# Room for the value rows, first splits, mask rows and a table load between projections and attention in an adaLN-FFN kernel

## The chip, the cores and the metric

One core of one Trainium2 chip runs the whole program. The metric is device time in microseconds (us), median of several executions; the rows of the profile come from one profiled execution. PE is TensorE, DVE VectorE, ACT ScalarE, POOL GpSimd, SP SyncE, which only issues DMAs here.

## What is computed

Two adaLN-like layers on x of 32 batches, 32 positions, 512 channels, all fp32. The first adds a low-rank mixture of experts of a long convolution. The second adds another one of an attention over 512 cached keys and 32 new ones. The part around the change, from the reference:

```python
q = jnp.einsum('bsd,ed->bse', x, Wq).reshape(bsz, seqlen, HQ, D)   # 32 x 32, HQ 32, D 128
k = jnp.einsum('bsd,ed->bse', x, Wk).reshape(bsz, seqlen, HK, D)   # HK 8
v = jnp.einsum('bsd,ed->bse', x, Wv).reshape(bsz, seqlen, HK, D)
q = _rope(_rmsnorm(q, q_norm_w), pos)
k = _rope(_rmsnorm(k, k_norm_w), pos)
k_all = jnp.concatenate([kc, k], axis=1)       # kc, vc: 16 pages of 32 positions from the cache
v_all = jnp.concatenate([vc, v], axis=1)
scores = jnp.einsum('bqhd,bkhd->bhqk', q, k_all) * SCALE           # 4 query heads share a key head
scores = jnp.where(valid[:, None, None, :], scores, -1e+30)
o = jnp.einsum('bhqk,bkhd->bqhd', jax.nn.softmax(scores, axis=-1), v_all)
```

## The kernel before

Each engine has its own instruction list, and semaphores order them. The stages are: convolution and first experts (to about 215 us), projections (to about 622), attention (to about 1248), output projection and second experts.

**Projections.** 12 chunks of 512 output columns: c = 0 to 7 queries, 8 and 9 keys, 10 and 11 values. Each has 8 tiles of 128 tokens; tile number s = 8c + t, so NROT = 80 tiles are normalised and rotated, s = 80 to 95 are value tiles, NST = 96. A tile is 12 matmuls of 128x512 (fp32 split in two rounded parts, three products) into PSUM bank t % 4, so TensorE (`project_chunk`, line 815) may be four tiles ahead of the engine that empties the banks. For value tiles it waits on v_cp, which counts ScalarE's copies. In `project_chunk` of ScalarE (line 1153) a value tile is copied to the staging area M_ST in M_, two pairs of 1024 columns, pair (t // 2) % 2. Before it, `stage_free` waits until the store that last read this half has landed (st_out). A key or query tile goes through normalise, GpSimd's addition, a transpose and `turned` into the same two halves. SP's `pair_store` (line 365) writes each pair, 512 KB, to DRAM: q = 0 to 3 within a chunk. VectorE uses the rope tables at M_TB (16 KB a partition) up to s = 79.

**SP's order.** SP issues in program order and waits in it. `chunk_moves(10, 9, None)` stores the last key pairs and value pairs 0 and 1. Then come the loads of lora_A and lora_B into x1T (nine DMAs), `queries` for batches 0 and 1 (line 337: queries 512 KB, new keys 128 KB; for later batches ten more cached pages of 128 KB each), and only then value pairs 2 and 3 of chunk 10, and the four of chunk 11. Once all value rows are in DRAM, `new_values` (line 425) reads those of batches 0 and 1. In the loop, `queries(b)` waits until all scores of batch b - 2 are done.

**GpSimd's order.** Behind its last rotation: `gather_keys(0)` (16 indirect DMAs of 128 KB), `gather_values(0)` (4 of 512 KB), `gather_keys(1)`, then a wait for the end of all projections, `mask_row(0)`, `mask_row(1)` (544 columns each, at M_MR, which lies in the weights of chunk 10), a wait for all stores, the zero fill of the second values buffer (line 597), `gather_values(1)`. In the loop `gather_keys`, `mask_row`, `gather_values` for each batch, with six of the sixteen pages by GpSimd and ten by SP.

**Attention.** 256 units (32 batches of 8 key heads); batches alternate between two buffers. For unit u: ScalarE's `split` (line 1218) rounds the keys (and, for even heads, the queries of two heads) into a ring of RING = 4 slots at M_KS, and VectorE's `split` (line 1698) subtracts for the low part. TensorE's `scores` (line 858) makes four products for the 544 keys. VectorE's `mask_min` (line 1710) adds the mask row and takes the minimum, ScalarE's `expo` (line 1234) is the exponential with its sum, VectorE's `normalise` scales, TensorE turns the probabilities (`turn`, four transposes), ScalarE copies them (`turned`), and `values` multiplies them with the cached values one unit later; the 32 new positions are done for four units at a time. In `two_batches`, per unit u: TensorE scores(u+2), turn(u), values(u-1); ScalarE expo(u+1), turned(u), split(u+4); VectorE mask_min(u+1), normalise(u), split(u+3). So unit 8, the first of batch 1, is split by ScalarE in step 4, and its k_in and q_in are awaited there; everything later on ScalarE, expo(6) first, is queued behind it.

Before the attention, TensorE waits for all 80 rotated and 16 value copies, ScalarE splits units 0 to 3 and VectorE waits for the same copies ahead of its splits of 0 to 2:

```python
for u in range(RING):          # ScalarE, line 1288
    split(0, u)
expo(0, 0)
```

The slots at M_KS reach from 27 to 44 KB, over the weights of even chunks (16 to 32 KB) and the high parts of x (32 to 48 KB): slots 0 and 1 end at 35.5 KB, before the high part of tile t = 7. M_TL (52 KB, rows for new positions) and M_OT (56 to 64 KB, outputs) lie in the place of the rope tables, as does the second half of M_QH (44 to 52 KB).

Of the kernel before, what the change touches and what calls it, by code (L numbers as in the profile page):

```python
# [8 lines left out]
ACT = mybir.ActivationFunctionType  # L9
# [20 lines left out]
NT = TOK // P  # L30
# [27 lines left out]
C_S = C_M + KR + KQ  # L58
# [35 lines left out]
M_XH, M_TB, M_ST, M_XL = 32 * KB, 48 * KB, 80 * KB, 88 * KB  # L94
X_XN, X_RA, X_RB, X_JK = 0, 4 * KB, 8 * KB, 12 * KB
NCH = (HQ + 2 * HK) * D // 512
NROT = (HQ + HK) * D // 512 * NT
NST = NCH * NT
# [3 lines left out]
def adaln_program(nc, x, len0, table, seqlens, log_dt, Cc, log_A, A_im, Dskip, base_w, base_b, ffnA, ffnB,  # L102
# [16 lines left out]
    with ExitStack() as ctx:  # L119
# [3 lines left out]
        def sem(name):  # L123
            return ctx.enter_context(nc.semaphore(name))
# [23 lines left out]
        def v(t, offset, *dims, p0=0, rows=P, dt=None):  # L148

            pitch = t[:, :].ap[0][0]  # L150
            return bass.AP(t, p0 * pitch + offset, [[pitch, rows], *[list(d) for d in dims]])

        def bank(k, cols=512, off=0, rows=P):
            return PS[0:rows, k * 512 + off:k * 512 + off + cols]
# [27 lines left out]
        pj_done, sq_ok, ms_ok, sc_ok = (sem(n) for n in ("pj_done", "sq_ok", "ms_ok", "sc_ok"))  # L182
        sd_ok, nw_ok, nf_ok, rs_ok = sem("sd_ok"), sem("nw_ok"), sem("nf_ok"), sem("rs_ok")
        ab_ok, rot_ok, rt_done, rt_cp, v_cp = (sem(n) for n in ("ab_ok", "rot_ok", "rt_done", "rt_cp", "v_cp"))
        st_out = [sem("st_out0"), sem("st_out1")]
        idx_ok, tr_in = sem("idx_ok"), sem("tr_in")
        k_in, v_in = [sem("k_in0"), sem("k_in1")], [sem("v_in0"), sem("v_in1")]
        q_in, vn_in = [sem("q_in0"), sem("q_in1")], [sem("vn_in0"), sem("vn_in1")]
# [17 lines left out]

        def slot_all(par, t=None):
            return v(M_ if t is None else t, par * SLOT, [512, 4], [1, 512])

        def next_slot(c):  # L210

# [29 lines left out]
        def wide(t, offset):  # L241
            return v(t, offset, [1, 512])
# [40 lines left out]
        def _(sp):  # L283
# [81 lines left out]
            def pair_store(c, q):  # L365
                late = isinstance(c, int) and c >= 10
                if late:
                    sp.wait_ge(v_cp, (c - 10) * NT + 2 * q + 2)
                else:
                    sp.wait_ge(rt_cp, c * NT + (2 * q + 2))  # L370
                if late:
                    dst = dap(vn, q * (2 * P * HK * D) + (c - 10) * 512, [[HK * D, P], [P * HK * D, 2], [1, 512]])
                elif isinstance(c, int) and c >= 8:
                    dst = dap(knT, q * (8 * P * HK * S) + (c - 8) * 128, [[HK * S, P], [P * HK * S, 8], [1, 128]])
                else:
                    dst = dap(qT, c * 128 + q * (8 * P * HQ * S), [[HQ * S, P], [P * HQ * S, 8], [1, 128]])
                src = v(M_, M_ST + (q % 2) * 1024, *(([512, 2], [1, 512]) if late else ([128, 8], [1, 128])))
                sp.dma_start(dst, src).then_inc(st_out[q % 2], 16)

            def chunk_moves(c, last, load, load_wo=None):  # L380
                if last is not None:
# [38 lines left out]


            for par in range(2):
                sp.wait_ge(st_out[par], 16 * NST // 4)

            def new_values(b, par):
                t, o = VAL[par]
# [59 lines left out]
        def _(pool):  # L486
# [101 lines left out]

            gather_keys(0, 0, True)
            gather_values(0, 0, True)  # L590
            gather_keys(1, 1, True)
            pool.wait_ge(pj_done, NST)
            mask_row(0, 0, True)
            mask_row(1, 1, True)
            for par in range(2):
                pool.wait_ge(st_out[par], 16 * NST // 4)
            nc.gpsimd.memset(v(M_, VAL[1][1] + 4096, [1, 1024]), 0.0).then_inc(zero_ok, 1)
            gather_values(1, 1, True)
            with pool.Fori(1, B // 2) as i:
# [7 lines left out]
        def _(pe):  # L607
# [243 lines left out]
                project_chunk(c, c % 2)  # L851

            pe.wait_ge(sc_ok, NROT)
            pe.wait_ge(v_cp, NST - NROT)

            pe.wait_ge(rt_cp, NROT)

            def scores(i, u):
# [70 lines left out]
            def two_batches(i):  # L929
                known = isinstance(i, int)  # L930
                for u in range(16):
# [9 lines left out]
                    elif not known or i >= 1:  # L941
                        tails(i - 1, u + 16 - GU)

            scores(0, 0)
            scores(0, 1)
            two_batches(0)
            with pe.Fori(1, B // 2 - 1) as i:
# [128 lines left out]
        def _(act):  # L1076
            def copy(o, i):
                return nc.scalar.activation(o, i, ACT.Copy)  # L1078
# [74 lines left out]
            def project_chunk(c, par):  # L1153
                known = isinstance(c, int)

                def normalise(s, g, b, early):
                    act.wait_ge(nf_ok, s + 1)
                    if not early:
                        act.wait_ge(ab_ok, s - 1)
                    for a in range(4):  # L1160
                        last = nc.scalar.activation(v(x1T, X_XN + g * 512 + a * P, [1, P]), bank(b, P, a * P), ACT.Copy,  # L1161
                                                    scale=stat[:, 16 + g * 4 + a:17 + g * 4 + a])
                    last.then_inc(sc_ok, 1)

                def stage_free(cc, t):

                    if t % 2 == 0 and not (isinstance(cc, int) and cc == 0 and t < 4):
                        act.wait_ge(st_out[(t // 2) % 2], cc * 32 + 16 * (t // 4))

                def turned(s, cc, t):  # L1170

                    act.wait_ge(rt_done, s + 1)
                    stage_free(cc, t)
                    copy(v(M_, M_ST + ((t // 2) % 2) * 1024 + (t % 2) * 512, [P, 4], [S, 4], [1, S]),
                         v(PS, (6 + t % 2) * 512, [S, 4], [P, 4], [1, S])).then_inc(rt_cp, 1)

                for t in range(NT):
                    s, g = c * NT + t, t % 2
                    act.wait_ge(pj_done, s + 1)
                    if not known or s < NROT:  # L1180
                        if not known or s >= 2:
                            act.wait_ge(nf_ok, s - 1)
                        if not known or s >= 1:
                            act.wait_ge(ms_ok, s)
                        for a in range(4):
                            last = nc.scalar.activation(v(x1T, X_JK + a * P, [1, P]), bank(t % 4, P, a * P), ACT.Square,  # L1186
                                                        accum_out=stat[:, g * 4 + a:g * 4 + a + 1])
                        last.then_inc(sq_ok, 1)
                        act.wait_ge(ms_ok, s + 1)
                        nc.scalar.activation(stat[:, 32 + g * 4:36 + g * 4], stat[:, g * 4:g * 4 + 4], ACT.Sqrt).then_inc(sd_ok, 1)  # L1190
                    if not known or 0 <= s - 1 < NROT:
                        normalise(s - 1, 1 - g, (t - 1) % 4, known and s < 3)
                    if not known or 0 <= s - 3 < NROT:
                        turned(s - 3, c if t >= 3 else c - 1, (t - 3) % NT)
                    if known and s >= NROT:
                        stage_free(c, t)
                        copy(wide(M_, M_ST + ((t // 2) % 2) * 1024 + (t % 2) * 512), bank(t % 4)).then_inc(v_cp, 1)
                    if t < 4 and not (known and c == NCH - 1):
                        chunk_job(next_slot(c)[0], 1 - par, t)
                    if t >= 4 and (not known or c < 8) and t % 2 == 0:  # L1200
                        act.wait_ge(tp_done, c * 8 + (56 + t - 3))
                        copy(wide(A_, c * 2048 + (t - 4) * 512), bank(4)).then_inc(wj_act, 1)

            project_chunk(0, 0)
            project_chunk(1, 1)
            act.wait_ge(x1_out, 16)
            for half in range(2):
                act.wait_ge(kst_out[half], 64)
            with act.Fori(1, 4) as i:
                project_chunk(i * 2, 0)  # L1210
                project_chunk(i * 2 + 1, 1)
            for c in range(8, NCH):
                project_chunk(c, c % 2)


            QIN = 16 * (2 + NPP - KG)

            def split(i, u):

                n = i * 16 + u  # L1220
                par, h = (u // HK) % 2, u % HK
                known = isinstance(n, int)
                if not known or n >= RING:
                    act.wait_ge(s_done, n - (RING - 1))
                if h == 0:
                    ii = i + u // 16
                    act.wait_ge(k_in[par], ii * (16 * KG) + 16 * NPP)
                    act.wait_ge(q_in[par], ii * QIN + 32)
                if h % 2 == 0:
                    copy(rounded(M_QH + par * HQ * S + h * P, 2 * P), v(M_, M_QT + par * HQ * S + h * P, [1, 2 * P])).then_inc(qh_ok, 1)  # L1230
                copy(rounded_blocks(M_KS + (u % RING) * 2 * KEYS, 9),
                     v(A_, A_KT + par * KTB + h * S, [256, 9], [1, S])).then_inc(kh_ok, 1)

            def expo(i, u):
                g = u % 2
# [49 lines left out]
                    if not known or i * 16 + u + RING < B * HK:  # L1285
                        split(i, u + RING)

            for u in range(RING):
                split(0, u)
            expo(0, 0)  # L1290
            two_batches(0)
            with act.Fori(1, B // 2 - 1) as i:
# [90 lines left out]
        def _(dve):  # L1383
# [306 lines left out]
                project_chunk(c, c % 2)  # L1690


            dve.wait_ge(rt_cp, NROT)
            dve.wait_ge(v_cp, NST - NROT)
            dve.wait_ge(wj_act, 64)
            dve.wait_ge(tp_done, 128)

            def split(i, u):

                par, h = (u // HK) % 2, u % HK  # L1700
# [36 lines left out]
                    if not known or i * 16 + u + RING - 1 < B * HK:  # L1737
                        split(i, u + RING - 1)

            for u in range(RING - 1):  # L1740
                split(0, u)
            mask_min(0, 0)
            two_batches(0)
            with dve.Fori(1, B // 2 - 1) as i:
# [109 lines left out]
```

## Time and profile before

| | |
|---|---|
| three runs | 1488.28, 1489.28, 1490.19 us; median 1489.28 |
| profiled execution | 1487.92 us, of it span 1486.1 us, mean granted TensorE clock 0.974 |
| PE busy | 1408.6 us (95% of the span) |
| DVE, ACT, POOL busy | 951.9 (64%), 901.2 (61%), 576.7 us (39%) |
| DMA | 295.08 MB, 199 GB/s over the span |

A busy share is an average over stages. What a change between two stages is worth is to be read there: in the timeline of each engine, where an idle time stands in brackets with what ended it, and in the chain of waits. Times are from the start of the span. The clock is in shares of full speed, and takes two values, 0.5 (1.2 GHz) and 1 (2.4 GHz); other values are means over a stretch.

### The profile page before, as it was taken

The page shows a single profiled execution, that of the slowest core. Times are in us where ns is not written, and L with a number is a line of the kernel's source. Part 1 is how long each engine was busy: PE and PEld are TensorE (multiplying, and loading weights), DVE is VectorE, ACT ScalarE, POOL GpSimd, SP SyncE. Part 2 cuts the span into 40 slices and gives each one's busy share as a digit, 9 for nine tenths or more (in the row PEclk, how much of TensorE's full clock was granted, in tenths as well). Part 3 has the DMA queues.
Part 4 walks back from the last instruction along what each step waited for, and adds up shares of the span by engine and source line. Part 5 has one row for each costly group of instructions (what it writes and reads, how often), then busy time and mean ns, then how long its engine had stood idle before and what let it go on. Part 6 is the DMA issues. An engine that isn't in the chain of part 4 may idle for free.

```text
span 1486.1 us, 31141 instructions
## 1 busy us (share of the span) xinstructions
PE 1408.6 (95%) x8757; PEld 1197.1 (81%) x8757; DVE 951.9 (64%) x2759; ACT 901.2 (61%) x2746; POOL 576.7 (39%) x680
## 2 busy tenths in 40 slices
PE   4989998988999999799999999999999999999999
PEld 3855556777777777599999999999999999888876
DVE  6435326777777784188888888788888886333334
ACT  3011125777777775288888888888888886333321
POOL 2100001233323235767777777677677760000000
PEclk8997999999999999899999999999999999999999
DMA  6701654454444345878888888888888885534401
GB/s 178 285 11 57 199 180 145 145 168 156 152 145 141 116 153 165 271 253 284 282 282 279 281 280 287 281 289 293 289 287 286 280 278 163 162 120 123 138 1 57
DMA packets 231144, 295.08 MB, mean 199 GB/s; under 512 B 29018, under 2 KB 167834, under 8 KB 231090
## 3 DMA queue, kind: packets, MB, share of 16 engines
q1 hardware_dynamic: 199890, 189.67, 39.0%
q0 software_dynamic: 31200, 104.73, 21.2%
q8 instruction: 28, 0.46, 0.1%
q14 instruction: 26, 0.21, 0.0%
HBM read 232.39 MB, written 61.95 MB: 198 GB/s over the span
## 4 chain that ended last, share of the span: by engine, by line
PE 72%; ACT 12%; DVE 9%; issue 3%; DMA 2%; SPq 2%; ACTq 0%; DVEq 0%
PE PS L612 62%; PE PS L609 11%; ACT x1T L1161 4%; ACT x1T L1186 4%; DVE stat L1400 3%; ACT M_ L1078 2%; DVE x1T L1397 1%; ACT R_ L1078 1%; ACT A_ L1078 1%; DVE A_ L1394 1%; DMA scratch_vn<-M_ 1%; DVE A_ L1397 1%; DVE R_ L1397 1%; DVE A_ L1679 1%; SPq L302 1%
## 5 line engine op out<-in xcount | busy, mean ns | idle before, releaser
L612 PE MATMUL PS<-R_ 128*128 128x512 f32 (+4 forms) x2952 | 712.3, 385 | 18.4 <-DVE R_ L1397 10.6
L612 PEld LDWEIGHTS PS<-R_ 128*128 128x128 f32 (+3 forms) x2952 | 526.1, 193 | 116.5 <-issue 12.0
L1078 ACT ACTIVATE M_<-PS 128x512 f32<-128x512 f32 (+2 forms) x490 | 270.8, 554 | 177.9 <-PE PS L609 99.6
L609 PE MATMUL PS<-cst,M_ 128*128 128x128 f32 x1632 | 253.2, 278 | 29.7 <-DVE A_ L1679 21.4
L609 PEld LDWEIGHTS PS<-cst,M_ 128*128 128x128 f32 x1632 | 200.7, 143 | 69.3 <-issue 34.3
L542 POOL TENSOR_TENSOR x1T<-x1T 128x512 f32<-128x512 f32 x80 | 102.9, 1286 | 383.1 <-DVE x1T L1397 383.1
L564 POOL DMA_INDIRECT A_<-scratch_kT,idc x212 | 207.2, 978 | 61.7 <-issue 53.8
L612 PE MATMUL PS<-M_ 128*128 128x128 f32 (+1 forms) x1408 | 226.8, 305 | 0.4 <-ACT M_ L1078 0.4
L1397 DVE TENSOR_TENSOR R_<-A_,R_ 128x288 fp32r<-128x288 f32 (+2 forms) x312 | 169.2, 544 | 75.5 <-ACT R_ L1078 74.9
L1719 DVE CUSTOM_DVE_ANT_0 M_<-PS,M_ 128x544 f32<-128x544 f32 x256 | 184.3, 720 | 37.3 <-issue 28.3
L612 PEld LDWEIGHTS PS<-M_ 128*128 128x128 f32 x1408 | 179.7, 192 | 28.9 <-issue 27.6
L612 PE MATMUL PS<-M_,A_ 128*128 128x128 f32 (+3 forms) x1536 | 199.3, 275 | 0.1
L1078 ACT ACTIVATE R_<-A_ 128x288 fp32r<-128x288 f32 (+2 forms) x312 | 156.2, 507 | 65.7 <-PE PS L612 60.3
L1238 ACT ACTIVATE M_<-M_,stat 128x544 f32<-128x544 f32 x256 | 189.2, 739 | 3.5 <-DVE stat L1719 1.8
L612 PEld LDWEIGHTS PS<-M_,A_ 128*128 128x128 f32 x1536 | 185.3, 192 | 1.4 <-issue 1.1
L612 PE MATMUL PS<-A_,M_ 128*128 128x256 f32 (+1 forms) x576 | 180.5, 403 | 0.0
L1397 DVE TENSOR_TENSOR R_<-M_,R_ 128x256 fp32r<-128x256 f32 (+2 forms) x176 | 84.1, 478 | 124.7 <-ACT R_ L1078 124.7
L1400 DVE TENSOR_SCALAR M_<-M_,stat 128x544 f32<-128x544 f32 x256 | 135.7, 530 | 9.1
L1397 DVE TENSOR_TENSOR x1T<-x1T,M_ 128x256 f32<-128x256 f32 (+1 forms) x240 | 110.1, 514 | 17.5 <-ACT x1T L1161 17.2
L612 PEld LDWEIGHTS PS<-A_,M_ 128*128 128x128 f32 x576 | 94.1, 189 | 15.3 <-issue 15.3
L1186 ACT ACTIVATE x1T<-PS 128x128 f32<-128x128 f32 x320 | 86.2, 312 | 26.9 <-PE PS L612 26.4
L1078 ACT ACTIVATE R_<-M_ 128x256 fp32r<-128x256 f32 (+3 forms) x176 | 70.3, 399 | 52.9 <-PE PS L612 51.5
(106 smaller groups left out, 1124.0 us busy)
## 6 DMA issues: line engine op xcount, KB each, us to landing
A_<-scratch_kT SPq DMA_DIRECT2D x300, 128.0 KB
scratch_qT<-M_ SPq DMA_DIRECT2D x32, 512.0 KB, 3.0
M_<-scratch_qT SPq DMA_DIRECT2D x32, 512.0 KB
scratch_oT<-M_ SPq DMA_DIRECT2D x30, 512.0 KB, 6.1
A_<-scratch_oT SPq DMA_DIRECT2D x8, 1920.0 KB, 10.5
A_<-scratch_kpad POOLq DMA_DIRECT2D x4, 2048.0 KB, 13.1
M_<-in_L_cond_k_cache SPq DMA_DIRECT2D x8, 1024.0 KB, 7.1
scratch_kT<-A_ SPq DMA_DIRECT2D x8, 1024.0 KB, 5.2
```

The lines of the kernel that those rows point to most:

```text
L302: sp.dma_start(v(M_ if t is None else t, par * SLOT + e * R0, [512, 4], [1, R0]), dap(w, (first + e) * HID * R0, [[R0, P], [P * R0, 4], [1 ...
L542: nc.gpsimd.tensor_tensor(wide(x1T, X_RA + g * 512), wide(x1T, X_RA + g * 512), wide(x1T, X_RB + g * 512), ALU.add).then_inc(rot_ok, 1)
L564: nc.gpsimd.indirect_dma_start(v(A_, A_KT + par * KTB + s * 256, [1, 256]), None, kT, bass.IndirectOffsetOnAxis(ap=idc[:, par * 20 + s:par ...
L609: return nc.tensor.transpose(o, i, cst[0:rows, C_ID:C_ID + rows])
L612: return nc.tensor.matmul(o, l, r, start=start, stop=stop)
L1078: return nc.scalar.activation(o, i, ACT.Copy)
L1161: last = nc.scalar.activation(v(x1T, X_XN + g * 512 + a * P, [1, P]), bank(b, P, a * P), ACT.Copy, scale=stat[:, 16 + g * 4 + a:17 + g * 4 ...
L1186: last = nc.scalar.activation(v(x1T, X_JK + a * P, [1, P]), bank(t % 4, P, a * P), ACT.Square, accum_out=stat[:, g * 4 + a:g * 4 + a + 1])
L1238: nc.scalar.activation(s, s, ACT.Exp, bias=stat[:, g:1 + g], scale=-1.0, accum_out=stat[:, 8 + g:9 + g]).then_inc(e_ok, 1)
L1397: return ve.tensor_tensor(o, a, b, op)
L1400: return ve.tensor_scalar(o, a, s1, s2, op0, op1) if op1 is not None else ve.tensor_scalar(o, a, s1, None, op0)
L1719: ve.tensor_tensor_reduce(v(M_, M_S + (u % NS) * KEYS, [1, KEYS]), v(PS, g * 1024 + 512 - 9 * S, [1, KEYS]), v(M_, M_MR + k * KEYS, [1, KE ...
```

## The change

- *Staging room.* Value pairs get a running number k = 0 to 7. k = 0, 1, 6, 7 use the two halves at M_ST as before, k = 2 to 5 four places at M_TB, once VectorE has done its last rotation (ab_ok). Their stores count a semaphore of their own, vt_out. SP and GpSimd wait for both counts where they waited for all stores (GpSimd only for st_out, which the last pairs count). ScalarE waits for vt_out ahead of expo(0, 0), as attention writes into this place.
- *First units.* ScalarE splits unit 0 behind the copy of tile 92 and unit 1 behind that of 94. VectorE subtracts for both ahead of its waits for the last copies. TensorE waits for the copies of tiles up to 93 ahead of scores(0, 0), and for the last two ahead of scores(0, 1).
- *Mask rows.* GpSimd makes both between the values' gathers of batch 0 and the keys' gathers of batch 1, and waits for chunk 10's end instead of chunk 11's.
- *Table load.* A one-column exponential behind the copy of tile 83 makes the load of its table come there.

The definitions of `split` and its neighbours on ScalarE are moved ahead of the calls of `project_chunk`, with no effect of their own. The core of the diff:

```diff
+        def value_rows(c, q):
+            k = (c - 10) * 4 + q
+            return (M_TB + (k - 2) * 1024) if 2 <= k < 6 else (M_ST + (k % 2) * 1024)
...
@@ sync, pair_store @@
-                src = v(M_, M_ST + (q % 2) * 1024, *(([512, 2], [1, 512]) if late else ([128, 8], [1, 128])))
-                sp.dma_start(dst, src).then_inc(st_out[q % 2], 16)
+                if late:
+                    src = v(M_, value_rows(c, q), [512, 2], [1, 512])
+                else:
+                    src = v(M_, M_ST + (q % 2) * 1024, [128, 8], [1, 128])
+                sp.dma_start(dst, src).then_inc(vt_out if late and 2 <= (c - 10) * 4 + q < 6 else st_out[q % 2], 16)
...
-                sp.wait_ge(st_out[par], 16 * NST // 4)
+                sp.wait_ge(st_out[par], 16 * (NROT // 4 + 2))
+            sp.wait_ge(vt_out, 64)
@@ gpsimd @@
-            gather_keys(1, 1, True)
-            pool.wait_ge(pj_done, NST)
+            pool.wait_ge(pj_done, NST - NT)
             mask_row(0, 0, True)
             mask_row(1, 1, True)
+            gather_keys(1, 1, True)
             for par in range(2):
-                pool.wait_ge(st_out[par], 16 * NST // 4)
+                pool.wait_ge(st_out[par], 16 * (NROT // 4 + 2))
@@ tensor @@
-            pe.wait_ge(v_cp, NST - NROT)
...
+            pe.wait_ge(v_cp, NST - NROT - 2)
             scores(0, 0)
+            pe.wait_ge(v_cp, NST - NROT)
             scores(0, 1)
@@ scalar, project_chunk @@
                     if known and s >= NROT:
-                        stage_free(c, t)
-                        copy(wide(M_, M_ST + ((t // 2) % 2) * 1024 + (t % 2) * 512), bank(t % 4)).then_inc(v_cp, 1)
+                        k = (c - 10) * 4 + t // 2
+                        if t % 2 == 0 and k < 2:
+                            stage_free(c, t)
+                        elif t % 2 == 0 and k == 2:
+                            act.wait_ge(ab_ok, NROT)
+                        elif t % 2 == 0 and k >= 6:
+                            act.wait_ge(st_out[k % 2], 16 * (NROT // 4 + 1))
+                        copy(wide(M_, value_rows(c, t // 2) + (t % 2) * 512), bank(t % 4)).then_inc(v_cp, 1)
+                        if s == NROT + 3:
+                            nc.scalar.activation(stat[:, 49:50], cst[:, C_S:C_S + 1], ACT.Exp)
+                        if s == NST - 4:
+                            split(0, 0)
+                        if s == NST - 2:
+                            split(0, 1)
...
-            for u in range(RING):
+            for u in range(2, RING):
                 split(0, u)
+            act.wait_ge(vt_out, 64)
             expo(0, 0)
@@ vector @@
-            dve.wait_ge(rt_cp, NROT)
-            dve.wait_ge(v_cp, NST - NROT)
-            dve.wait_ge(wj_act, 64)
-            dve.wait_ge(tp_done, 128)
...
-            for u in range(RING - 1):
-                split(0, u)
+            split(0, 0)
+            split(0, 1)
+            dve.wait_ge(rt_cp, NROT)
+            dve.wait_ge(v_cp, NST - NROT)
+            dve.wait_ge(wj_act, 64)
+            dve.wait_ge(tp_done, 128)
+            split(0, 2)
             mask_min(0, 0)
```

## Rows read from the trace of the kernel before

**Rows 1.** The page, chain that ended last: share of the span by engine.
```profile
PE 72%; ACT 12%; DVE 9%; issue 3%; DMA 2%; SPq 2%; ACTq 0%; DVEq 0%
```

**Rows 2.** Chain of waits, 560 to 650 us: start, length in us, what.
```profile
597.62 11.27 DMA scratch_vn<-M_
```

**Rows 3.** TensorE's timeline: start, us, line, instructions merged [idle before, what ended it].
```profile
581.72 22.06 PE L612 MATMUL PS<-R_ 128*128 128x512 f32 x96
609.63 12.80 PE L612 MATMUL PS<-R_ 128*128 128x512 f32 x48 [5.85 <-ACT M_ L1078]
624.44 0.63 PE L612 MATMUL PS<-R_ 128*128 128x288 f32 x3 [2.01 <-DVE R_ L1397]
...
629.70 0.67 PE L609 MATMUL PS<-cst,M_ 128*128 128x128 f32 x4 [0.46 <-DVE M_ L1400]
...
634.82 0.60 PE L609 MATMUL PS<-cst,M_ 128*128 128x128 f32 x4
...
644.01 0.60 PE L609 MATMUL PS<-cst,M_ 128*128 128x128 f32 x4
...
651.50 1.06 PE L612 MATMUL PS<-M_ 128*128 128x128 f32 x8
```

**Rows 4.** ScalarE's timeline, 570 to 650 us.
```profile
608.98 1.09 ACT L1078 ACTIVATE M_<-PS 128x512 f32<-128x512 f32 x2 [15.44 <-DMA scratch_vn<-M_]
...
625.02 1.28 ACT L1238 ACT_TABLE_LOAD   x1
...
640.95 0.41 ACT L1078 ACTIVATE R_<-M_ 128x256 fp32r<-128x256 f32 x1
641.26 0.43 ACT L1078 ACTIVATE R_<-A_ 128x288 fp32r<-128x288 f32 x1
```

**Rows 5.** VectorE's timeline, 570 to 650 us.
```profile
627.31 0.72 DVE L1719 CUSTOM_DVE_ANT_0 M_<-PS,M_ 128x544 f32<-128x544 f32 x1 [1.95 <-PE PS L612]
...
628.94 0.16 DVE L1726 RECIPROCAL stat<-stat 128x1 f32<-128x1 f32 x1 [0.26 <-ACT M_ L1238]
629.14 0.50 DVE L1400 TENSOR_SCALAR M_<-M_,stat 128x544 f32<-128x544 f32 x1
629.56 0.45 DVE L1397 TENSOR_TENSOR R_<-A_,R_ 128x288 fp32r<-128x288 f32 x1
```

**Rows 6.** GpSimd's timeline, 500 to 680 us.
```profile
623.06 0.95 POOL L564 DMA_INDIRECT A_<-scratch_kT,idc  x1 [0.31 <-issue]
624.01 0.32 POOL L583 COPY seqc<-seqf 128x1 f32<-128x1 f32 x1
...
630.19 0.95 POOL L597 MEMSET M_<- 128x1024 f32 x1
...
635.38 0.94 POOL L575 DMA_INDIRECT M_<-in_L_cond_v_cache,idc  x1 [0.30 <-issue]
```

**Rows 7.** Stretches: busy us of each engine, granted clock, DMA share, GB/s.
```profile
603.80:609.60 5.80, 0.00 (x0) 0.00 (x0) 0.00 (x0) 0.62 (x2) 4.36 (x6) 0.72 1.04 418
...
630.00:632.00 2.00, 2.00 (x11) 1.67 (x10) 1.97 (x8) 1.59 (x4) 1.79 (x3) 0.55 0.00 0
...
268.40:271.80 3.40, 3.40 (x10) 2.63 (x9) 2.63 (x8) 1.91 (x6) 0.99 (x1) 0.50 0.33 101
...
626.50:627.00 0.50, 0.00 (x0) 0.00 (x0) 0.00 (x0) 0.00 (x0) 0.50 (x1) 1.00 0.00 0
...
642.00:642.50 0.50, 0.50 (x7) 0.50 (x6) 0.50 (x3) 0.50 (x3) 0.41 (x3) 1.00 0.00 0
```

**Rows 8.** TensorE's timeline in the projections, 256 to 276 us.
```profile
267.44 0.63 PE L609 MATMUL PS<-cst,M_ 128*128 128x128 f32 x4 [2.73 <-DVE A_ L1679]
```

**Rows 9.** Stores of value rows, all eight: from issue to landing.
```profile
DMA to landing us min/median/max: 2.9/5.0/14.3
```

**Rows 10.** GpSimd's key gathers, 603 to 624 and 640 to 1248 us: ns min/median/max.
```profile
L564 POOL DMA_INDIRECT A_<-scratch_kT,idc x16: 942/949/992, 604.2 to 623.1; - x16
...
L564 POOL DMA_INDIRECT A_<-scratch_kT,idc x180: 945/952/1130, 642.9 to 1210.3; - x180
```

More of the change, by code:

```diff
@@ L184, in adaln_program @@
         ab_ok, rot_ok, rt_done, rt_cp, v_cp = (sem(n) for n in ("ab_ok", "rot_ok", "rt_done", "rt_cp", "v_cp"))
-        st_out = [sem("st_out0"), sem("st_out1")]
+        st_out, vt_out = [sem("st_out0"), sem("st_out1")], sem("vt_out")
         idx_ok, tr_in = sem("idx_ok"), sem("tr_in")
@@ L1202, in project_chunk @@
                         copy(wide(A_, c * 2048 + (t - 4) * 512), bank(4)).then_inc(wj_act, 1)
[L1204 to L1213, printed above, removed]
             QIN = 16 * (2 + NPP - KG)
@@ L1232, in split @@
                      v(A_, A_KT + par * KTB + h * S, [256, 9], [1, S])).then_inc(kh_ok, 1)
+            project_chunk(0, 0)
+            project_chunk(1, 1)
+            act.wait_ge(x1_out, 16)
+            for half in range(2):
+                act.wait_ge(kst_out[half], 64)
+            with act.Fori(1, 4) as i:
+                project_chunk(i * 2, 0)
+                project_chunk(i * 2 + 1, 1)
+            for c in range(8, NCH):
+                project_chunk(c, c % 2)
             def expo(i, u):
```

## Prediction

> **What bounds the kernel now.** I read the page first, then the chain of waits around the end of the projections, then the timelines of the engines between 570 and 662 us, then windows of the same stretch. The page's chain is TensorE for 72% of the span [rows 1], so time comes out only where TensorE is idle, slowed, or made to start later than it could. The attention loop behind 636 us has next to no TensorE idle time, so a gain ahead of it carries through to the end, unless the loop's own inputs are then late.
>
> The seam between projections and attention is where it stands still. TensorE ends the value tile s=91 at 603.78 (581.72 + 22.06) and starts s=92 at 609.63: idle for 5.85 us on a bank that ScalarE has not emptied [rows 3]. ScalarE sat for 15.44 us before its copy at 608.98, and the profile names a store of the value rows as what ended that [rows 4]: the store of rows k=2 was issued at 597.62, behind the LoRA and query loads on SP's queue, and took 11.27 us to land [rows 2]. Then the last four tiles take 12.80 us, where eight took 22.06 before the gap (11.03 for four), because the clock had fallen [rows 3]. From their end, 622.43, to the first transpose of probabilities at 629.70 are 7.27 us more: splits of units 0 to 2, scores, the mask row (VectorE's first masked minimum waits 1.95 us and starts at 627.31 [rows 5], just behind GpSimd's mask row that began at 624.01 [rows 6]), exponential, normalisation.
>
> **The change part by part.**
> (a) *Room for value rows.* Pairs k=2 to 5 go into the rope tables' place, k=6 and 7 wait for stores that were issued long before. The 15.44 us wait of ScalarE goes, with it TensorE's 5.85 us, and the low clock behind it: 12.80 - 11.03 = 1.77 us. Next late would be ScalarE's own copies of 0.6 us each, which fit into a tile of 2.76 us. Together 7.62 us; the projections would end at 603.78 + 11.03 = 614.81.
> The new wait stands on ScalarE ahead of the first exponential: the four stores of k=2 to 5 must have landed. Its last one can be issued at about 604.5 (after the copy of s=91). Landings of these stores took 2.9 / 5.0 / 14.3 us (least, median, most) [rows 9], so 607.4 to 618.8; the exponential is wanted at about 617.4. The price at the front is 0 to 1.4 us; I take 0, and it would be covered by the give-back in (e).
> (b) *Early splits.* Units 0 and 1 are split in ScalarE's gaps after tiles 92 and 94, scores(0) needs only the copies of 92 and 93. ScalarE now waits for batch 0's keys and queries inside the value chunk. If these are late, TensorE is not held, as all four remaining tiles have their banks by then; only the copies of 93 to 95 would come late. Behind 614.81 there remain: the copy of s=95 (0.60), unit 2 on ScalarE (0.41 + 0.43 [rows 4]), its subtraction on VectorE (0.45), then from the masked minimum to the transpose as before, 629.70 - 627.31 = 2.39 [rows 3, 5]. That is 4.28, less some 0.1 of overlap: 4.2 instead of 7.27, a gain of 3.1 us. The mask row's wait is part of this.
> (c) *Mask rows between gathers.* They start when chunk 10 is done, so after the value gathers of batch 0, ready by about 610: off the path. They take 630.19 - 624.01 = 6.18 us [rows 6], and all of this now stands **ahead of** the sixteen key gathers of batch 1. GpSimd's total is unchanged, so the zero fill stays at 630.19 and the value gathers of batch 1 still end as before, the last issue starting at 635.38.
> (d) *Early table load.* 1.28 us, put into a gap of ScalarE in chunk 10; before, it ran at 625.02 while scores and mask were awaited [rows 4]. Cover then: the mask wait. Without it, the load would now sit in (b)'s chain, so its move keeps 1.28 us from showing; it adds none to the sum. It delays one weight copy by about 1.5 us, needed only for chunk 11 some 6 us later: nothing.
> (e) *Clock behind the seam.* From 629.70 to 634.82 two units took 5.12 us, with a mean clock of 0.55 at 630 to 632 [rows 3, 7]. TensorE's gap of 2.01 us ahead of 624.44 [rows 3] was the first of several before it. With three scores in 4.2 us and no mask wait the gaps shrink below 1 us, so I expect no fall here: VectorE's work per unit is 0.45 + 0.72 + 0.16 + 0.50 = 1.8 us, TensorE's pace (644.01 - 634.82) / 4 = 2.3 us; I take 4.0 for the two, gain 1.1 (0.5 to 1.4).
> The front is then 7.62 + 3.1 + 1.1 = 11.8 us earlier.
>
> *What is late next.* Unit 8 is the first of batch 1. Before, ScalarE split it at 640.95 (its queries) and 641.26 (its keys) [rows 4], with the keys long there. Shifted by 11.8 it would do so at 629.2. But the last key gather now starts at 623.06 + 6.18 = 629.24. Before, the DMA engines were at rest at 626.5 to 627.0 [rows 7], at most 3.4 us after the start of the last gather; I take 3.2, with 2.9 to 5.0 by the stores as ends. So keys land at 632.4 (632.1 to 634.2). From there: split 0.41 + 0.43, subtraction 0.45, masked minimum 0.72, reciprocal 0.16 and scaling 0.50 less overlap = 2.5, so the transpose of unit 6 (in order behind unit 8's split on both engines) is at 634.9, where the front alone would allow 644.01 - 11.8 = 632.2. Give-back 2.7 us, leaving **9.1 us**. Up to 2.7 us of delay at the front is absorbed here.
> Then the values of batch 1. They are read at 651.50 - 9.1 = 642.4 [rows 3]. Their last gather still starts at 635.38 and the DMA engines were idle at 642.0 to 642.5 [rows 6, 7], so they land by 642.0: just in time, if the transfers run as before.
> Last the clock. TensorE idles some 2.5 us while it waits for unit 8's keys. The nearest row is the gap of 2.73 us in the projections at 267.44, behind which the clock stood at its lower level, 1.2 GHz (0.50), from 268.4 to 271.8 [rows 7, 8]. That is worth up to half of 3.4 us, 1.7; part of it falls where TensorE isn't late, so I take 1.2 (0 to 1.7).
> Sum: 5.85 + 1.77 + 3.1 + 1.1 - 2.7 - 1.2 = 7.9 us. The profiled execution took 1487.92 us (span 1486.1), the median of the three runs is 1489.28; 1487.92 - 7.9 = 1480.0 for it, **1481.4** against the median.
>
> *Pages weighed.* Sixteen key gathers alone took 949 ns in the median; 180 of them beside VectorE's attention work took 952, at most 1130 [rows 10]. So GpSimd's issue is hardly held up by VectorE. Against this the Trainium skill (SBUF — State Buffer, SBUF: two separate sides) says that a VectorE instruction in a two-port mode keeps GpSimd from writing its DMA descriptors until it ends. This change puts about nine of batch 1's gathers beside attention work that had VectorE to themselves before; worked out from rows, each held for one scaling of 0.50 us, the keys would land 4.5 us later and the gain would be 9.1 - 4.5 - 1.2 = 3.4 us. The trace speaks against it.
> By the skill (DMA: Bandwidth & Descriptors, Anatomy of one DMA — SWDGE (gpsimd) path) a transfer takes about 2.0 us plus its bytes over 436 GB/s, which makes an estimated 2.3 us for a key gather of 128 KB, 0.9 less than I take; the gain would be 8.8.
>
> **The rivals.** All in time against the median.
> 1. Keys gate, clock stays high: 1489.28 - 9.1 = 1480.2. For it: the gap is shorter than the 2.73 us of [rows 8], and the 2.01 us gap at 624.44 was not followed by a fall at once. Chance 0.30.
> 2. Values of batch 1 late. SP's query, key and page loads of batch 2 wait for unit 7's scores, so they now start at about 634 instead of 642 and share the DMA engines with the last value gathers. 512 + 128 KB and five pages of 128 KB are 1.28 MB, at 418 GB/s [rows 7] 3.1 us: landing at 645.1, gain 9.1 - 2.7 = 6.4, 1482.9. Chance 0.12.
> 3. The front alone decides (keys land far sooner than by any row): gain 11.8, 1477.5. Against it: the last gather isn't even issued at 629.2. Chance 0.03.
> 4. The change doesn't do what it says: ScalarE's wait for the value rows is gone, but it sits as long for batch 0's keys, queries or the stores ahead of the exponential, or VectorE keeps GpSimd from its gathers (above). A gain of 0 to 4.5 us, about 1487 in the middle. The DMA engines are full at 603.8 to 609.6 [rows 7]. Chance 0.09, half of it below 3 us.
> 5. Slower: the stores of all value rows are now in flight beside the gathers, and batch 1's keys land 14.3 us behind their last issue, as the slowest store did [rows 9]: 643.5 instead of 632.4, which is 11.1 later, so 2.0 slower than before, with a low clock behind it (1.7) 3.7: 1493.0. It decides from a landing after 641.5, 12.3 us behind the issue. Chance 0.02.
>
> **How the numbers follow.** The forecast has 0.44, rivals 1 to 5 have 0.30, 0.12, 0.03, 0.09, 0.02. The range of 8 in 10 takes in the forecast, rivals 1 and 2 and the bounds of landing (keys at 634.2 take 1.8 more: 1483.2) and of the three runs' spread of about 1 us each way: 1478.8 to 1484.6. About 0.2% (3 us) is what a measurement of this kernel can tell from no change. Faster by more than that: 0.44 + 0.30 + 0.12 + 0.03 + half of rival 4 = 0.93; less 0.01 for what I haven't thought of, 0.92. Within: 0.05. Slower: 0.03.
>
> **What would show it.** Right: no gap of TensorE between tiles 91 and 92, projections ending near 614.8, first transpose near 619, ScalarE waiting for keys ahead of unit 8 until about 632.4, GpSimd's memset near 630, transposes of unit 6 near 635 with a stretch of low clock near it. Wrong: a wait of ScalarE for DMA inside chunk 11 or ahead of the first exponential beyond 620; a wait of TensorE for the values of unit 8; key gathers well above 0.95 us each; or an attention loop whose pace has changed, since I take it as shifted only.

## The result and the profile after

The changed kernel took 1479.51 us (median of 4 runs, 1479.13 to 1480.56) against 1488.78 us (also of 4; the prediction had three of them): a ratio of 0.9939 (0.9922 to 0.9956), 9.3 us faster. A second measurement, beside the experiments, gave 0.9955 (0.9939 to 0.9971), 6.6 us.

| | before | after |
|---|---|---|
| profiled execution, span | 1487.92, 1486.1 us | 1479.43, 1477.6 us |
| PE busy | 1408.6 us | 1406.1 us |
| POOL busy | 576.7 us | 578.3 us |
| mean granted clock | 0.974 | 0.977 |

Single executions differ by a few us in the stages ahead of the seam, so below I also compare profiles from a common point: the start of the last transposes out of x1T in the projections, 577.64 in the kernel before, 578.25 in this one. From there to the end of the span it is 908.5 us before and 899.4 after (899.7 in the second measurement): 9.1 and 8.8 us less. Each such figure is of one execution.

TensorE's timeline of the changed kernel, 570 to 650 us, which answers to [rows 3] (start, length, merged instructions, in brackets the idle time ahead and what ended it):

```profile
578.25 0.60 PE L617 MATMUL PS<-cst,x1T 128*128 128x128 f32 x4
...
582.32 33.29 PE L620 MATMUL PS<-R_ 128*128 128x512 f32 x147
...
617.88 0.63 PE L620 MATMUL PS<-R_ 128*128 128x288 f32 x3 [0.88 <-DVE stat L1735]
...
619.46 0.66 PE L617 MATMUL PS<-cst,M_ 128*128 128x128 f32 x4 [0.51 <-DVE M_ L1421]
...
623.31 0.60 PE L617 MATMUL PS<-cst,M_ 128*128 128x128 f32 x4
...
629.91 0.60 PE L617 MATMUL PS<-cst,M_ 128*128 128x128 f32 x4
...
633.38 0.66 PE L620 MATMUL PS<-R_ 128*128 128x288 f32 x3 [1.52 <-DVE R_ L1418]
...
634.65 0.66 PE L617 MATMUL PS<-cst,M_ 128*128 128x128 f32 x4 [0.17 <-DVE M_ L1421]
...
643.79 1.16 PE L620 MATMUL PS<-M_ 128*128 128x128 f32 x8 [1.45 <-DMA M_<-in_L_cond_v_cache,idc]
```

The twelve tiles of 12 matmuls and the first scores run in one piece, where [rows 3] has a gap of 5.85 us. The first transpose of probabilities is at 619.46, unit 5's at 629.91, unit 6's at 634.65: 4.74 us for a step that takes 2.60 in the loop. A second place where TensorE waits is unit 8's values, 1.45 us.

ScalarE's timeline of the changed kernel, against [rows 4]:

```profile
584.87 1.28 ACT L1213 ACT_TABLE_LOAD   x1
...
607.10 0.60 ACT L1086 ACTIVATE M_<-PS 128x512 f32<-128x512 f32 x1 [2.12 <-PE PS L620]
607.59 0.41 ACT L1086 ACTIVATE R_<-M_ 128x256 fp32r<-128x256 f32 x1
...
617.83 0.75 ACT L1258 ACTIVATE M_<-M_,stat 128x544 f32<-128x544 f32 x1 [1.01 <-DVE stat L1735]
...
632.08 0.42 ACT L1086 ACTIVATE R_<-M_ 128x256 fp32r<-128x256 f32 x1 [2.52 <-DMA A_<-scratch_kT,idc]
```

No copy of a value tile from s=84 on waits for a DMA any more (that of s=82, at 583.28, still waits 3.52 us for a store of key rows, as it did before with 3.62), unit 0 is split at once behind tile 92's copy, and the first exponential waits for VectorE, not for the stores. Behind it the one DMA wait left is the last row: the keys of batch 1, ahead of unit 8.

GpSimd's timeline of the changed kernel, against [rows 6]:

```profile
604.01 0.19 POOL L591 COPY seqc<-seqf 128x1 f32<-128x1 f32 x1
...
609.45 0.20 POOL L566 COPY idc<-tabi 128x16 int32<-128x16 int32 x1
...
629.40 0.95 POOL L572 DMA_INDIRECT A_<-scratch_kT,idc  x1 [0.30 <-issue]
...
635.32 0.94 POOL L583 DMA_INDIRECT M_<-in_L_cond_v_cache,idc  x1 [0.30 <-issue]
```

The mask rows take 5.44 us (604.01 to 609.45) and the gathers behind them run without a break; memset (630.35) and last value gather are where they were. GpSimd's list hasn't become shorter, and now the attention meets it.

### The profile page after: what moved, and what is told of

It is laid out like the page before. It is cut to its first block, busy times and chain, and to the rows that moved or that the text cites. A ratio compares the mean times of both kernels' runs of the same rounds, so it can differ in the third digit from the quotient of the medians.

```text
span 1477.6 us, 31142 instructions
## 1 busy us (share of the span) xinstructions
PE 1406.1 (95%) x8757; PEld 1195.3 (81%) x8757; DVE 951.6 (64%) x2759; ACT 901.4 (61%) x2747; POOL 578.3 (39%) x680
## 4 chain that ended last, share of the span: by engine, by line
PE 62%; issue 29%; POOL 5%; DVE 2%; DMA 1%; POOLq 0%; ACT 0%; DVEq 0%
PE PS L620 53%; PE PS L617 9%; POOL x1T L550 4%; DVE A_ L1415 1%; DVE A_ L1418 1%; DMA M_<-in_L_cond_v_cache,idc 1%; POOL A_ L572 0%; DVE A_ L1421 0%; DVE M_ L1418 0%; DMA biasc<-in_L_ffn_base_b 0%; DMA scratch_vn<-M_ 0%; POOLq L547 0%; POOL M_ L583 0%; POOLq L549 0%; DVE R_ L1418 0%
## 5 line engine op out<-in xcount | busy, mean ns | idle before, releaser
L1086 ACT ACTIVATE R_<-A_ 128x288 fp32r<-128x288 f32 (+2 forms) x312 | 156.3, 506 | 65.7 <-PE PS L620 60.3
```

## The experiments

Two theories. **Gates**: the time behind the seam is set by the input that comes last for unit 6 (behind unit 8's keys) and for unit 8 (its values), and parts that start the attention earlier count only up to these. **Additive parts**: each part is worth the idle time that it removes. In the table, "from the point" is the time from the last x1T transposes to the end of the span, in one profiled execution of each kernel; the ratio is from all runs of the kernel (4 to 10) and those of the kernel before beside them (4 to 27). The executions of one kernel spread by up to 7.4 us (no_room), and by the medians of the runs the gain over before is mostly 1 to 2.5 us smaller than by the profiles (9.3 and 6.6 us for the changed kernel, 6.7 for room_mask, 2.5 for no_room, 12.0 for masks_on_vector). So a difference of less than about 1 us between two rows of the last column is a reading of two executions and not a result.

| run | ratio to before | from the point |
|---|---|---|
| kernel before | 1 | 908.5 |
| changed kernel (two measurements) | 0.9939, 0.9955 | 899.4, 899.7 |
| room_only | 1.0016 (1.0007 to 1.0026) | 908.4 |
| mask_only | 0.9997 (0.9987 to 1.0006) | 906.8 |
| no_room | 0.9980 (0.9967 to 0.9994) | 903.6 |
| room_mask | 0.9955 (0.9942 to 0.9967) | 899.9 |
| mask1_late | 0.9971 (0.9958 to 0.9983) | 901.1 |
| third_row | 0.9970 (0.9958 to 0.9981) | 901.6 |
| masks_on_vector | 0.9921 (0.9907 to 0.9934) | 895.4 |
| vector_no_splits | 0.9941 (0.9926 to 0.9956) | 898.9 |
| vector_no_load | 0.9935 (0.9915 to 0.9956) | 898.0 |
| loads_wait | 1.0008 (0.9996 to 1.0021) | 907.9 |

**room_only.** The kernel before with `value_rows`, vt_out and its waits, as in the diff above, and nothing else of it.

> The kernel before with the staging room alone. Theory of gates (a stage starts when the last of its inputs is there, and GpSimd's list is the longest): ScalarE's 15.4 us wait and TensorE's 5.85 us gap in chunk 11 go, the projections end near 615, but GpSimd still makes the mask rows at 624.0 behind the key gathers of batch 1, so VectorE's first masked minimum stays at 627.3 and the first transpose at 629.7. Time within 1 us of before (1488.8), at most 1.7 us more if the clock falls in the longer gap. Rival theory of additive parts (each part is worth the idle time that it removes): 7.6 us faster, 1481.2.

Nothing gained: 908.4 us from the point, and the runs even a little slower than before. VectorE's timeline of room_only:

```profile
627.92 0.72 DVE L1734 CUSTOM_DVE_ANT_0 M_<-PS,M_ 128x544 f32<-128x544 f32 x1 [9.08 <-issue]
```

The 5.85 us gap of TensorE is gone, and VectorE waits for GpSimd's mask row until 627.92, as in [rows 5]. TensorE idles 7.56 us ahead of its third scores, and the clock is at 0.50 behind it. The largest single item of the change, taken alone, moved a wait. It also brought a cost that neither theory has. ScalarE's timeline of room_only:

```profile
628.73 1.28 ACT L1252 ACT_TABLE_LOAD   x1 [10.25 <-DVE stat L1734]
```

In [rows 4] this load of the exponential's table runs at 625.02, ahead of the masked minimum; here it begins only behind it. From the masked minimum to the first transpose it takes 4.02 us (627.92 to 631.94, at the low clock) where [rows 3, 5] have 2.39, so the first transpose is about 1 us further behind the point than before.

**mask_only.** The kernel before with GpSimd's order of the changed kernel.

> The kernel before with the mask rows moved ahead of the key gathers of batch 1, nothing else. Both theories: the masked minimum starts at about 625.5 instead of 627.3, the first transpose at 627.9, gain 1.8 us (0.3 to 3.0 with the clock behind it), 1487.0. Gates: the keys of batch 1 land at about 632, where unit 8 wants them only at 639, so the 6 us by which they are later cost nothing.

906.8 against 908.5: 1.7 us of the 1.8 expected by the profile, though the runs' interval (0.9987 to 1.0006) can't tell it from nothing. So by the profiles the two parts give 0.1 and 1.7 us alone. The keys of batch 1, now later, cost nothing here: ScalarE has no wait for them.

**room_mask.** Both together, without early splits and table load.

> The kernel before with the staging room and the moved mask rows, without the early splits and the early table load. Theory of gates: the first transpose of probabilities comes 5.7 us behind the projections' end instead of 4.2, but ScalarE's wait for unit 8's keys shrinks from 2.5 us to 1.0, the transposes of unit 6 and all behind it stay: within 0.4 us of the changed kernel. Additive parts: 1.5 us slower than it.

899.9 us: 8.6 of the 8.8 to 9.1 us of the whole change. 0.1 and 1.7 add up to 1.8, so additivity falls. The runs say the same: 0.9955 (0.9942 to 0.9967), where 1.8 us would be 0.9988. Its first transpose is 44.8 us behind the point where the changed kernel's is 41.2, a difference of 3.6 us and not the 1.5 that I expected. By unit 5 it is 4.4 us, at unit 6 it is 2.3, at unit 10 it is 0.5, and 0.2 to 0.5 at the end: room_mask waits neither for the keys nor for the values of batch 1, where the changed kernel waits for both. So the end was met as expected, but it took the second gate too, not the keys' alone. Where the other 2 us came from shows in the timelines of TensorE and ScalarE in room_mask:

```profile
618.18 1.06 PE L620 MATMUL PS<-R_ 128*128 128x288 f32 x3 [2.01 <-DVE R_ L1412]
```

```profile
621.11 1.28 ACT L1252 ACT_TABLE_LOAD   x1 [2.36 <-DVE stat L1734]
```

The scores run at the low clock (the same three took 0.63), and the table load, which in [rows 4] ran while ScalarE waited, now begins only when the masked minimum is there.

**no_room.** The changed kernel with staging as before.

> The changed kernel without the staging room: early splits, early table load and moved mask rows stay. TensorE's gap of 5.85 us and the low clock behind it are back, the projections end near 622.5, the first transpose comes 4.2 us later at 626.7, the two units behind it take 3.9 instead of 5.1 us: gain 3.0 + 1.2 = 4.2 us over before, 1484.6, that is 5.1 slower than the changed kernel. Additive parts: 9.3 - 7.6 = 1.7 us over before, 1487.1.

903.6: 4.9 us of gain by the profile, 3.9 of it by unit 10, where gates said 4.2 and additive parts 1.7. ScalarE waits 14.5 us for a store of value rows and TensorE 4.95 us, nearly as before. The medians of the runs give 2.5 us, and the interval of their ratio (0.9 to 4.9 us) takes in both theories, so this run decides between them by its profile only. What falls additivity is room_mask.

**mask1_late.** The second mask row behind the key gathers:

```diff
-            mask_row(1, 1, True)
             gather_keys(1, 1, True)
+            mask_row(1, 1, True)
```

> The changed kernel with the mask row of batch 1 behind the key gathers instead of ahead. The keys land 2.7 us earlier, near 629.3, and ScalarE's wait of 2.52 us ahead of unit 8 shrinks to under 0.4 us; GpSimd's value gathers of batch 1 stay where they are. Gates: TensorE reaches unit 8's values 2.3 us earlier and waits for them 3.7 instead of 1.45 us, time as the changed kernel (1479.5) within 0.5 us. Rival (the keys alone decide, the wait for values only follows): 2.3 us faster, 1477.2.

ScalarE no longer waits for keys, and TensorE waits 3.75 us for unit 8's values (3.7 expected): the gain at the first gate is lost at the second. The rival, 2.3 us faster, falls. But the whole is 901.1, 1.6 us slower than the changed kernel, which I hadn't expected. TensorE's timeline of mask1_late, then stretches of it (busy us of PE, PEld, DVE, ACT, POOL, granted clock, DMA share, GB/s):

```profile
645.50 1.57 PE L620 MATMUL PS<-M_ 128*128 128x128 f32 x8 [3.75 <-DMA M_<-in_L_cond_v_cache,idc]
```

```profile
645.00:647.00 2.00, 1.50 (x9) 1.50 (x10) 0.00 (x0) 0.00 (x0) 1.61 (x4) 0.77 1.06 386
647.00:649.00 2.00, 2.00 (x10) 1.91 (x9) 0.00 (x0) 0.00 (x0) 1.92 (x2) 0.50 0.84 301
```

The values come 65.7 us behind the point (65.5 in the changed kernel), so the gate itself hasn't moved. Behind the longer gap the clock falls to its lower level, and from the values to unit 10's transposes it takes 3.79 us instead of 2.27: that is 1.5 of the 1.6 us. Two waits of about 1.5 us cost less than one of 3.75.

**third_row.** A third row of 2.1 us on GpSimd, ahead of the two:

```diff
+            nc.gpsimd.tensor_scalar(v(M_, M_MR, [1, KEYS]), v(cst, C_POS, [1, KEYS]), cst[:, C_S:C_S + 1], FAR,
+                                    ALU.is_ge, ALU.mult).then_inc(extra_ok, 1)
+            pool.wait_ge(extra_ok, 1)
             mask_row(0, 0, True)
```

> The changed kernel with a third mask-like row of 2.2 us on GpSimd ahead of the two (it is overwritten; nothing else is left out or added). Gates: the keys and values of batch 1 come 2.3 us later, TensorE's gap ahead of unit 8 grows from 1.5 to 3.8 us, the clock falls behind it, and the wait for unit 8's values goes or shrinks; from the projections' end on 2.3 us slower than the changed kernel, whether the clock falls or not. Rival (GpSimd isn't on the path): no change.

901.6 against 899.5 (mean of two): 2.1 us slower for 2.2 us of work, TensorE's gap 4.10 us, its wait for the values gone, the clock at 0.50 from 640 to 642. At unit 6 it is 2.6 us behind the changed kernel, the low clock makes this 4.0, and the missing wait for the values gives back 1.7. So GpSimd's list ahead of the gathers is on the path; that the whole is later by about the length of the row comes out of these three together.

**masks_on_vector.** The two first mask rows move to VectorE, which has nothing to do in chunk 11:

```diff
 # GpSimd: only the two copies of seqc stay; VectorE, ahead of split(0, 0):
+            dve.wait_ge(pj_done, NST - NT)
+            for par in range(2):
+                ts(v(M_, M_MR + par * KEYS, [1, KEYS]), v(cst, C_POS, [1, KEYS]), seqf[:, par:par + 1], ALU.is_ge,
+                   FAR, ALU.mult).then_inc(mrow_ok, 1)
```

> The changed kernel with the first two mask rows on VectorE, which is idle there for 20 us, instead of on GpSimd ahead of the key gathers: 5 us less in GpSimd's list. Gates: keys of batch 1 near 627, its values by 639, both ahead of need, so the steps 5 to 6 and 9 to 10 of TensorE fall from 4.74 and 4.32 us to about 2.6 each: 3.8 us faster than the changed kernel, 12.9 than before (0.9914). Rival (the next input, batch 2's pages by SP or the DMA engines' rate, takes over): under 1.5 us faster than the changed kernel, with a new wait for DMA at unit 16.

VectorE's timeline of masks_on_vector:

```profile
595.82 0.92 DVE L1420 TENSOR_SCALAR M_<-cst,seqf 128x544 f32<-128x544 f32 x2 [5.80 <-PE PS L619]
```

Both rows take 0.92 us, where GpSimd needed 5.44. TensorE's steps from unit 5 to 6 and from 9 to 10 are 2.60 us each (4.74 and 4.32 in the changed kernel), and no wait for keys or values is left. 895.4: 4.1 us less than the changed kernel (3.8 expected), 0.9921 of before (0.9907 to 0.9934). The medians of the runs, measured together, are 1475.7 and 1481.05 us. The rival's new wait at unit 16 isn't there. This is the fastest version that I ran.

**vector_no_splits.** masks_on_vector without the early splits and the early load.

> The kernel with the mask rows on VectorE, without the early splits and the early table load. With GpSimd's masks in place these two parts were worth 0.3 us (899.5 against 899.9 us from the last transposes of the projections to the end). Theory of gates: they were hidden by the wait for batch 1's keys; with that wait gone they count in full, 3.6 us as the first transpose is later (2.0 until the first scores, 1.3 for the table load, the rest low clock): 899.0 instead of 895.4. Rival (the parts have little worth of their own): within 0.5 of 895.4.

898.9: 3.5 us slower. The same two parts were worth 0.2 to 0.5 us in the changed kernel (room_mask). With the gates gone they count in full.

**vector_no_load.** Only the early exponential is left out.

> The kernel with the mask rows on VectorE, with the early splits, without the early table load alone. Where the changed kernel's other parts stood without it, the load ran behind ScalarE's wait for the first masked minimum (621.11, 1.28 us). Theory: the load lies on the path: the first transpose is 1.3 us later and so is the end, 896.7 us instead of 895.4. Rival, as in the kernel before (625.02): the load runs while ScalarE waits, no change.

898.0, 2.6 us slower, not 1.3. ScalarE's timeline of vector_no_load, then TensorE's:

```profile
618.42 1.28 ACT L1255 ACT_TABLE_LOAD   x1 [0.99 <-DVE stat L1732]
```

```profile
621.35 1.11 PE L616 MATMUL PS<-cst,M_ 128*128 128x128 f32 x4 [1.79 <-DVE M_ L1418]
```

The load lies on the path with its 1.28 us, and TensorE's gap grows by as much (1.79 where it was 0.52). The transposes behind it take 1.11 us instead of 0.66, with the clock at 0.50 from 622 to 624: the other 1.3 us. So the load alone makes 2.6 of the 3.5 us of vector_no_splits, and leaving out the splits as well costs 0.9 more.

**loads_wait.** The changed kernel with one wait more on SP:

```diff
             new_values(1, 1)
+            sp.wait_ge(v_in[1], 64)
             with sp.Fori(1, B // 2) as i:
```

> The changed kernel, with SP waiting for the values of batch 1 before it issues the loads of batch 2. If these loads share the DMA engines with the last value gathers and so make them late, TensorE's wait for the values of unit 8 (1.45 and 1.63 us in two runs) falls under 0.4 us; if not, it stays. The price is put on purpose: the loads start some 7 us later, so a wait of 3 to 5 us for batch 2's pages ahead of unit 16, and the whole is 2 to 4 us slower than the changed kernel.

The wait of TensorE for unit 8's values is gone, and SP was released by the same values. SP's timeline of loads_wait:

```profile
642.12 0.38 SPq L344 DMA_DIRECT2D M_<-scratch_qT  x1
```

This is at most 6.5 us behind the start of the last value gather (635.61). In the changed kernel, where SP issued its loads from 634.54 on, TensorE got the values 8.5 us behind that start (635.32 to 643.79). So these loads do hold up the last value gathers, by about 2 us, and TensorE's step from unit 9 to 10 by 1.7 (4.32 instead of 2.61). The price is larger than I said, 8.4 us and not 2 to 4. The wait ahead of ScalarE's unit 16 in loads_wait:

```profile
660.59 0.42 ACT L1087 ACTIVATE R_<-M_ 128x256 fp32r<-128x256 f32 x1 [9.27 <-DMA A_<-scratch_kT]
```

Unit 16 needs batch 2's pages. Delaying them isn't a remedy; shortening GpSimd's list is.

## Why the prediction was right, and where not

The measured 1479.5 lies in the range (1478.8 to 1484.6), 1.9 us below the forecast of 1481.4 and 0.7 below rival 1. By its own steps, with both profiles counted from the common point:

| step | predicted | measured |
|---|---|---|
| (a) end of projections earlier | 7.6 | 7.8 (44.8 to 37.0) |
| (b), (c) end to first transpose | 7.27 to 4.2 | 4.2 |
| (e) first two units | 5.1 to 4.0 | 3.85 |
| mask rows ahead of the keys | 6.2 | 5.44 |
| last key gather's start to ScalarE's release | 3.2 | 2.7 (629.40 to 632.08) |
| release to unit 6's transposes | 2.5 | 2.6 |
| give-back at unit 6 | 2.7 | 2.1 |
| low clock behind that gap | 1.2 | 0 |
| wait for unit 8's values | 0 | 1.45 (1.63 again), 1.7 in the step from unit 9 to 10 |

- The front and its sum were right: 11.8 us predicted, 12.1 measured at unit 5 (63.8 to 51.7 us behind the point).
- That the gain would be cut by the keys of batch 1 was right, and third_row, mask1_late and masks_on_vector show it from three sides. The size was 0.6 off: GpSimd made the mask rows in 5.44 us (2.11 each for the row itself, where those of [rows 6] took 2.47 and 2.27), and the landing was quicker.
- **The clock term failed.** I took 1.2 us from the gap of [rows 8]. The gap was 1.52 us and not the 2.5 that I worked out, as units already in hand kept TensorE going until 631.9, and in neither of two profiles did the clock fall. Where I made the gap longer, it fell (4.10 us in third_row, 3.75 in mask1_late).
- **The values' landing failed** as a term of 0. They came 8.5 us behind the start of the last gather. The mechanism was rival 2's, priced there at 2.7 us. TensorE waited 1.45 us, the step took 1.7 more, and loads_wait shows that SP's loads are the cause.
- These two misses nearly cancel (1.2 against 1.45 to 1.7), which is luck: that the forecast lies so near doesn't show its last terms right. So rival 1's time was met, though not by rival 1: it had no wait for values.
- (d) was half right. The load adds nothing where it stands. Its worth without the cover was put at 1.28 us; vector_no_load shows 2.6, with the clock. In the changed kernel itself it is covered by the keys' wait.
- The new vt_out wait, bounded at 0 to 1.4 us and taken as 0, cost 0 in the changed kernel: ScalarE's first exponential waited for VectorE alone. But in the kernels that have this wait and no early load, the table load comes behind the masked minimum (room_only, room_mask); there the staging room isn't free.
- The remaining 0.9 us: at unit 10 the changed kernel is 8.2 us ahead (76.0 to 67.8), at the end 9.1. In the profiled execution of before, ScalarE waited 1.4 us for a page at 932, and from unit 10 to the output projection it took 598.3 us (mask_only too, with a wait of 1.3 us) against 597.4. But room_only, whose attention has the order of before, took 597.4 as well, and no_room has no such wait either. What makes the wait at 932 come and go is open. It sets the kernel before back by 0.9 us in every comparison of the last column, but for mask_only's.
- The key gathers of batch 1 took 0.95 us in the median with a maximum of 1.13, beside VectorE's work too. The Trainium skill (SBUF — State Buffer, SBUF: two separate sides) says that a VectorE instruction in a two-port mode keeps GpSimd from writing its DMA descriptors until it ends. Such a hold-up did not show; whether VectorE's instructions here run in that mode, no run shows.
- The last key gather took 2.7 us to ScalarE's release. The estimate of 2.3 us by the Trainium skill (DMA: Bandwidth & Descriptors, Anatomy of one DMA — SWDGE (gpsimd) path) is nearer to it than my 3.2. For a value gather of 512 KB the same rule makes an estimated 3.2 us; for the last of four, beside SP's loads, 8.5 were measured.

## What to carry to other kernels

When a stage is made to start earlier, list what feeds its later units and at what time each engine's list delivers it: the gain ends there, and a part that shows nothing alone (0.1 us for the staging room) can be most of the gain together with another. Parts behind a gate should be judged again after the gate is gone: the early splits and load were worth 0.2 to 0.5 us before, 3.5 after. Look for the idle engine that does the gating work faster, here VectorE with 0.92 us for 5.44. And look at what a new wait moves, not only at how long it lasts.

## What the hardware showed that I had not expected

- Two waits of 1.5 us (1.52 and 1.45, 1.57 and 1.63) left the clock at 2.4 GHz; one of 3.75 us was followed by a stretch at 1.2 GHz, which made the whole 1.5 us longer. But a gap of 2.01 us was followed by low-clock scores in room_mask (1.06 instead of 0.63 us), and one of 1.79 us by low-clock transposes in vector_no_load, while the gap of 2.01 us in [rows 3] was not followed by a fall at once. The length of a single gap doesn't tell it.
- ScalarE's automatic table load ran ahead of the wait for the masked minimum in the kernel before (625.02, the exponential began at 628.07) and in mask_only (626.23, 627.68). It ran right behind it in room_only, room_mask, vector_no_splits and vector_no_load (621.11 in room_mask), and these four have the wait for vt_out ahead of the exponential. The wait was not tried by itself; the cost is 1.28 us on the path, and 2.6 with the clock in vector_no_load.
- A mask row of 544 columns takes 2.1 us on GpSimd and 0.46 on VectorE.
